# Moving the output sum of a recurrent layer from VectorE to ScalarE and GpSimd, and reordering VectorE's steps

**Trace summary.** How to read it: one execution, slowest core, us unless ns; L and a number is a source line. 1 busy time by engine, 2 the same in 40 slices (tenths; PEclk the granted TensorE clock), 3 DMA queues, 4 the chain that set the end, 5 groups by cost and what they waited for, 6 DMA issues and landing times.

```text
span 388.8 us, 16764 instructions
## 1 busy us (share of the span) xinstructions
PE 377.9 (97%) x5970; PEld 329.0 (85%) x5970; DVE 340.5 (88%) x1314; ACT 260.4 (67%) x696; POOL 207.9 (53%) x678
## 2 busy tenths in 40 slices
PE   7899999999999999999999999999999999999986
PEld 3688888999898989999889999999999898998643
DVE  5558898999899999999999999999999999977985
ACT  3757676676676766766767666767767666666664
POOL 3345566565555655655556555655565556543420
PEclk9989999999999999999999999999999999999999
DMA  7911112234342232533332323343332223210231
GB/s 264 392 37 44 42 43 54 48 83 83 85 83 73 68 45 70 85 84 83 83 83 61 69 54 72 84 83 85 83 82 61 63 59 49 56 43 16 44 83 40
DMA packets 51922, 30.30 MB, mean 78 GB/s; under 512 B 34304, under 2 KB 50816, under 8 KB 51456
## 3 DMA queue, kind: packets, MB, share of 16 engines
q1 hardware_dynamic: 50976, 27.93, 29.4%
q10 hardware_dynamic: 864, 1.31, 1.0%
HBM read 17.17 MB, written 4.19 MB: 55 GB/s over the span
## 4 chain that ended last, share of the span: by engine, by line
PE 86%; DVE 4%; DMA 3%; issue 2%; SPq 2%; POOL 2%; ACT 1%; DVEq 0%; POOLq 0%; ACTq 0%
PE z_bank L1228 27%; PE z_bank L1280 14%; PE down_bank L1405 7%; PE z_bank L1314 7%; PE u_bank L1359 7%; PE g_bank L1359 7%; PE front L1260 7%; PE front L1273 7%; DMA x_in<-x 3%; PE front L1325 2%; PE g_bank L1337 1%; PE g_bank L1344 1%; POOL kept_lo L243 1%; ACT state L445 1%; POOL kept L235 0%
## 5 line engine op out<-in xcount | busy, mean ns | idle before, releaser
L235 POOL TENSOR_TENSOR kept<-state,scaled_gate 128x32 f32<-128x32 f32 x220 | 59.0, 268 | 124.5 <-ACT state L445 123.4
L445 ACT ACTIVATE state<-z_bank 128x32 f32<-128x32 f32 x256 | 50.5, 197 | 98.1 <-PE z_bank L1228 94.2
L1228 PEld LDWEIGHTS z_bank<-kept_hi,a_part 128*128 128x128 f16 x2040 | 83.0, 96 | 23.7 <-DVE kept_hi L793 9.9
L1228 PE MATMUL z_bank<-kept_lo,a_part 128*128 128x16 f16 x2040 | 90.4, 170 | 1.6 <-POOL kept_lo L243 1.0
L1228 PE MATMUL z_bank<-kept_hi,a_part 128*128 128x16 f16 x2040 | 89.3, 170 | 2.1 <-DVE kept_hi L793 1.8
L1228 PEld LDWEIGHTS z_bank<-kept_lo,a_part 128*128 128x128 f16 x2040 | 68.8, 96 | 8.4 <-POOL kept_lo L243 2.2
L243 POOL TENSOR_TENSOR kept_lo<-kept,kept_hi 128x32 f16<-128x32 f32 x220 | 54.4, 247 | 28.1 <-DVE kept_hi L793 15.1
L793 DVE TENSOR_TENSOR kept_hi<-state,scaled_gate 128x32 f16<-128x32 f32 x255 | 49.0, 192 | 18.2 <-ACT state L445 14.8
L1405 PE MATMUL down_bank<-w_q,hq_t 128*128 128x256 bf16 x256 | 55.6, 271 | 0.6 <-ACT hq_t L556 0.5
L521 ACT ACTIVATE silu<-g_bank,gu_step 128x512 f32<-128x512 f32 x64 | 44.0, 687 | 13.5 <-PE g_bank L1359 13.5
L931 DVE TENSOR_TENSOR h<-silu,u_bank 128x256 f32<-128x256 f32 x120 | 49.7, 416 | 0.2
(11 more groups left out here) (112 smaller groups left out, 738.4 us busy)
## 6 DMA issues: line engine op xcount, KB each, us to landing
x_in<-x SPq DMA_DIRECT2D x32, 128.0 KB, 2.3
ctx_in<-ctx_t SPq DMA_DIRECT2D x32, 128.0 KB, 2.3
x_res<-x SPq DMA_DIRECT2D x32, 128.0 KB, 2.1
out<-x_out SPq DMA_DIRECT2D x32, 128.0 KB, 1.7
w_f<-w_gate SPq DMA_DIRECT2D x1, 1024.0 KB, 8.3
w_f<-w_up SPq DMA_DIRECT2D x1, 1024.0 KB, 9.3
w_f<-w_down SPq DMA_DIRECT2D x1, 1024.0 KB, 11.3
hq_t<-hq SPq DMA_TRANSPOSE x30, 3.2
```

What stands on the lines that cost most here:

```text
L235: ops.tensor_tensor(kept[:, :, :], state_before(eng, tile, s), scaled_gate[tile % 2][:, :, s, :], ALU.mult).then_inc(kept_done[s], 1)
L445: nc.scalar.activation(state[tile % 2][:, :, s, :], z[tile % 2][:, :, s, :], ACT.Tanh, scale=z_scale).then_inc(state_done[s], 1)
L1228: last = nc.tensor.matmul(z[tile % 2][:, n, s, :], a_part[part][:, k, n * P:(n + 1) * P], kept_part[:, k, :], start=False, stop=True, skip ...
```

**Timings so far.**

| What | Value |
|---|---|
| time, median of 3 runs | 389.83 us (389.58 to 390.49) |
| profiled execution | 390.61 us, span 388.8 us |
| TensorE (PE) busy | 377.9 us, 97% |
| VectorE (DVE) busy | 340.5 us, 88% |
| ScalarE (ACT) busy | 260.4 us, 67% |
| GpSimd (POOL) busy | 207.9 us, 53% |
| chain that ended last | PE 86%, DVE 4%, DMA 3%, issue 2%, SPq 2%, POOL 2%, ACT 1% |
| PE busy from 200 to 300 us | 100.00 us of 100 |
| granted clock from 200 to 300 us | 1.00 |

**Task.**

```python
def step(carry, xs):                       # over the 256 positions, x layer-normed
    r, state = carry
    r = decay * r + kt * vt                # kt = vt = ctx: a square, then a scan
    inp = (qt * r) @ Wi.T + bi
    gate = sigmoid(inp @ Wg.T + bg)
    blended = gate * state + (1.0 - gate) * inp
    state = tanh(blended @ A.T + inp @ Bm.T)
    out = state @ Wo.T + bo
...
x = x + recurrence(layernorm(x), ctx)      # called x2 in the kernel
y = act_quant(layernorm(x))                # 127 / max|y| per row
h = silu(y @ gate_q.T) * (y @ up_q.T)
x = x + act_quant(h) @ down_q.T            # x_out in the kernel
```

**Change tried.** For the tiles 0 to 24 the output is split as it was for 28 and 29: ScalarE scales the down product into x_out behind the first half of silu, and GpSimd adds x2 behind step 4. The ring of x2 grows to 5 buffers, and the waits follow. On VectorE the output leaves the loop, kept_hi of step 0 moves ahead of the greatest value of h's last quarter, the scan moves from ahead of step 1 to ahead of step 3, and the stats of x take the place of the output.

```diff
-SHARED_OUTPUTS = (TILES - 4, TILES - 3)
+SHARED_OUTPUTS = tuple(range(TILES - 7)) + (TILES - 4, TILES - 3)
+X2_RING = 5
...
+        def scaled_outputs(tile):
+            return sum(t <= tile for t in SHARED_OUTPUTS)
...
             def added_output(tile):
+                if not active(tile):
+                    return
                 after(pool, out_done, tile - 1)
-                pool.wait_ge(down_scaled, tile - SHARED_OUTPUTS[0] + 1)
+                pool.wait_ge(down_scaled, scaled_outputs(tile))
                 xo = x_out[tile % 2]
-                nc.gpsimd.tensor_tensor(xo[:, :], xo[:, :], x2[tile % RING][:, :], ALU.add).then_inc(out_done, 1)
+                nc.gpsimd.tensor_tensor(xo[:, :], xo[:, :], x2[tile % X2_RING][:, :], ALU.add).then_inc(out_done, 1)
...
                 kept_full(pool, nc.gpsimd, p, 4)
                 kept_low(pool, nc.gpsimd, p, 4)
+                added_output(p - 5)
                 kept_full(pool, nc.gpsimd, p, 5)
                 kept_low(pool, nc.gpsimd, p, 5)
...
                 silu_half(p - 2, 0)
+                scaled_output(p - 5)
                 new_state(p, 1)
...
             def residual(tile):
-                after(dve, out_done, tile - RING)
-                nc.vector.tensor_tensor(x2[tile % RING][:, :], wo_ps[tile % 2], x_res[tile % RING][:, :],
+                after(dve, out_done, tile - X2_RING)
+                nc.vector.tensor_tensor(x2[tile % X2_RING][:, :], wo_ps[tile % 2], x_res[tile % RING][:, :],
...
                     clamp_z(p)
-                    max_quarter(p - 3, 3)
                     kept_high(p, 0)
                     prepare(p, 0)
+                    max_quarter(p - 3, 3)
                     max_quarter(p - 3, 2)
                     gate_up_step(p - 2)
                     h_largest(p - 3)
-                    scan(p + 2)
+                    kept_high(p, 1)
                     h_clipped(p - 3)
-                    kept_high(p, 1)
                 kept_here(p, 1)
                 prepare(p, 1)
                 h_inverse(p - 3)
                 h_scaling(p - 3)
-                output(p - 5)
+                norm_stats(p + 3, 1)
                 residual(p - 1)
                 kept_high(p, 2)
                 prepare(p, 2)
-                norm_stats(p + 3, 1)
                 norm_stats(p - 1, 2)
+                down_step(p - 3)
                 norm_mean(p - 1, 2)
-                down_step(p - 3)
+                if p > 0:
+                    scan(p + 2)
                 kept_high(p, 3)
```

More of the change, by code:

```diff
@@ L121, in gated_recurrence_ffn @@
         x_res = ring("x_res", RING, [P, DIM])
-        x2 = ring("x2", RING, [P, DIM])
+        x2 = ring("x2", X2_RING, [P, DIM])
         y = sb("y", [P, DIM])
@@ L807, in norm_stats @@
                     after(dve, x2_done, tile)
-                source = (x_in if n == 1 else x2)[tile % RING]
+                source = x_in[tile % RING] if n == 1 else x2[tile % X2_RING]
                 nc.vector.bn_stats(stats[n - 1][:, :], source[:, :]).then_inc(stats_done[n - 1], 1)
@@ L879, in normed @@
                 after(dve, y_round_done, tile - 1)
-                nc.vector.tensor_scalar(y[:, :], x2[tile % RING][:, :], mv[1][:, 0:1], rstd[1][:, :], ALU.subtract,
+                nc.vector.tensor_scalar(y[:, :], x2[tile % X2_RING][:, :], mv[1][:, 0:1], rstd[1][:, :], ALU.subtract,
                                         ALU.mult).then_inc(y_done, 1)
@@ L977, in down_step @@
                 after(dve, h_clip_done, tile)
-                after(dve, out_done, tile - 2)
+                if tile - 2 in SHARED_OUTPUTS:
+                    dve.wait_ge(down_scaled, scaled_outputs(tile - 2))
+                else:
+                    after(dve, out_done, tile - 2)
                 nc.vector.tensor_scalar(d_step[tile % 2][:, :], h_clip[:, :], 1.0 / QMAX, w_mean[:, 2:3], ALU.mult,
@@ L1022, in output @@
                 nc.vector.scalar_tensor_tensor(x_out[tile % 2][:, :], down_ps, d_step[tile % 2][:, :],
-                                               x2[tile % RING][:, :], ALU.mult, ALU.add).then_inc(out_done, 1)
+                                               x2[tile % X2_RING][:, :], ALU.mult, ALU.add).then_inc(out_done, 1)
             norm_stats(0, 1)
@@ L1398, in down_block @@
                     if tile - 1 in SHARED_OUTPUTS:
-                        pe.wait_ge(down_scaled, tile - SHARED_OUTPUTS[0])
+                        pe.wait_ge(down_scaled, scaled_outputs(tile - 1))
                     else:
```

**Predicted.** It took TensorE to bound the steady part. Step 2's gain of up to 0.12 us a tile, less 0.06 for the scan and 0.03 for GpSimd's sum, left 0.03 to 0.04, about 0.9 us: 388.9 us, range 387.2 to 390.6.

**Effect.** The edit cost 3.0% of the run time.

The change makes the kernel slower: 402.22 us against 389.78 (median of 4 runs each), ratio 1.030, interval 1.0271 to 1.0325. The profiled execution took 402.01 us, with a span of 400.1 us.

The account below looks back on a forecast made before the run.

Parts of the forecast that it names:

- strongest way to slower: GpSimd's sum makes kept of step 5 0.1 us late, the scan takes all step 2's gain: 25 tiles lose 0.06 us each.
- where the gain lies: Step 2: without the output on VectorE and the wait for x2's buffer, kept_hi begins earlier, up to 0.12 us a tile.
- the scan stops 0.06 us of the gain: Between steps 2 and 3: the 0.76 us scan replaces 0.41 us stats, so VectorE reaches step 3's kept_hi near 211.5 us.
- the later scan touches no wait that ends last: Scan moved from ahead of step 1 to ahead of step 3: claimed to touch no wait that ends last; no size given.
- the sum of x_out on GpSimd costs 0.03 us: Ahead of step 5's kept on GpSimd: a 0.73 us sum in a 0.73 us gap makes kept begin 0.03 us late.

**Why the prediction was wrong.**

It forecast 388.9 us, with a range of 387.2 to 390.6, and 0.48 for faster; measured were 402.22 us. Its strongest way to slower, a GpSimd sum slowed by VectorE, stood at 391.3.

**The main cause** is that the new order lets GpSimd's layer norm of the input run over VectorE's scan, and the half-precision share of the state (kept_hi) that step 3 of the recurrence waits for, right behind the scan, is held up until the norm ends. The norm takes 1.08 us in place of 0.56, and the share of step 3 0.37 us in place of 0.19 in the mean. With the norm alone moved ahead of step 2 on GpSimd, and the scan left where the change put it, the kernel took 392.98 us: 9.2 of the 12.4 us came back. Of the 0.36 us a tile that this run gains, 0.28 lie in the steps 3 and 4, which the norm held up, and 0.08 in step 5, where the sum of x_out then met less of the candidate.

**Right: where the gain lies.** The forecast was up to 0.12 us a tile from step 2, by taking the output off VectorE and freeing the buffer of x2. In step 2 kept_hi began 0.24 us after the tanh in place of 0.38, and the step fell from 1.428 to 1.316 us. No run separates the output from the buffer. With the norm and the sum both moved on GpSimd (390.42 us) a tile took 10.88 us against 11.03; some 0.06 us of this 0.15 lie in the steps 1 and 7, where none was forecast.

**Wrong: the scan stops 0.06 us of the gain.** The prediction counted when VectorE gets to kept_hi of step 3. The start was sound: it began 0.28 us after the tanh began, before 0.23. But it then took twice as long. The count went by durations from the kernel before, where the norm did not run beside the scan, and did not ask what GpSimd runs while the scan runs. The step "the later scan touches no wait that ends last" failed here: step 3 lost 0.23 us a tile, step 4 0.06. With the norm and the sum out of the way step 3 took 1.214 us against 1.209 before, so the scan's place by itself cost almost nothing.

**Wrong: the sum of x_out on GpSimd costs 0.03 us.** Its own length was right, 0.73 us. The cost was looked for behind it on GpSimd, where kept of step 5 began 0.27 us after the tanh as before, and fell on VectorE: the candidate (fresh share times input projection) takes 0.69 us beside it, 0.43 alone, and makes kept_hi of step 5 late, 0.19 us a tile. With the sum alone moved behind step 5 the kernel took 397.83 us, step 5 was back at 1.33 us, and nothing appeared in step 6. The way to slower named the same two engines, but with GpSimd as the one that loses.

**Wrong by omission: the start.** The sum was for 25 steady tiles. In tile 0 the same reordering puts the stats of tile 3's x ahead of step 2, and so step 2 behind the wait for that load, which lands near 19 us behind the weights; kept_hi of step 2 moves from 15.95 to 19.54 us. With these stats behind step 2 again in phase 0 alone, the time fell from 390.42 to 387.42 us, the two GpSimd moves being made in both.

The two overlaps do not add up exactly: the norm moved alone gives back 9.2 us, the sum moved alone 4.4, and both together 11.8, since the norm's move by itself already shortens step 5. The tiles 1 to 3 also lost about 1.2 us in the change (30.10 to 64.69 us before, 32.50 to 68.25 with it). In tile 1 the steps 2 and 3 are 0.34 us longer each. In step 2 the timeline shows the stats of x (at 34.17 us) between the weights' rounding and the residual sum, ahead of kept_hi, where before they stood behind it: the output whose time they were to fill is formed only from phase 5 on. With the scan alone put back ahead of step 1, step 3 of tile 1 is as short as before, and step 2 is not. No run moves those stats back in the phases 1 to 4, so that part is read from the timeline and not shown by a run; in the fastest kernel, of 387.42 us, the tiles 1 to 3 still take 0.9 us more than before.

The Trainium skill, page "SBUF — State Buffer", section "SBUF: two separate sides", says that VectorE and GpSimd share a pair of SBUF ports under an exclusive lock, which a VectorE operation takes when it reads two inputs from SBUF, against a GpSimd operation that reads SBUF, and that the other then waits. The trace agrees in kind: the scan, the candidate and kept_hi each read two SBUF inputs and met this, while the sum in its later place ran beside the greatest values of h, which have one, at 0.73 and 0.41 us in the mean.

**What to carry to other kernels.**

Before an operation moves to GpSimd, or moves on VectorE, look at what the other of the two runs at that time: an operation with two SBUF inputs can cost more there than its row says, and the cost may fall on a short link behind it. A move in a software-pipelined loop is to be followed through the first phases as well, where a load of a later tile can stand in the way of an early step. When undoing one part of a reordering, check that what stood around it has not moved too: with the scan alone put back ahead of step 1 the kernel still took 400.02 us, because a greatest value that used to stand ahead of step 0's kept_hi now stood between it and the scan, and step 1 rose from 1.50 to 1.77 us.

**What the runs showed of the hardware.**

An overlap of VectorE and GpSimd delayed a third operation. In the change the scan (206.67 to 207.43 us) and the norm (206.61 to 207.70) ran over each other; the scan kept its 0.76 us, the norm ended 0.27 us after it, and kept_hi, which followed the scan on VectorE, ended at 207.74, just behind the norm. By the rows the norm began 0.06 us ahead of the scan and was still the one that was stretched; no run here shows what decides that. The candidate, 0.43 us alone, also ended 0.27 us after the sum (210.20 and 210.47).

The stall at the start had a second price. Busy time and clock in stretches of 2 us, the changed kernel, from 18 us on (length, busy time of PE, PEld, DVE, ACT and POOL, granted clock of TensorE, share and GB/s of the DMA):

```profile
18.00:20.00 2.00, 0.23 (x8) 0.23 (x8) 0.52 (x2) 0.00 (x0) 0.14 (x1) 0.76 1.10 357
20.00:22.00 2.00, 2.00 (x21) 1.81 (x19) 1.05 (x7) 1.23 (x3) 0.64 (x2) 0.50 0.26 74
22.00:24.00 2.00, 2.00 (x24) 1.45 (x22) 0.77 (x2) 0.65 (x3) 0.29 (x2) 0.50 0.01 4
24.00:26.00 2.00, 2.00 (x24) 1.66 (x24) 0.63 (x1) 0.48 (x2) 1.76 (x3) 0.53 0.00 0
```

and with the norm ahead of step 2, the sum behind step 5 and, in phase 0 alone, the stats of x behind step 2 again:

```profile
18.00:20.00 2.00, 1.34 (x17) 0.93 (x15) 0.60 (x3) 1.23 (x3) 0.00 (x0) 1.00 1.09 365
20.00:22.00 2.00, 2.00 (x34) 1.69 (x34) 1.62 (x8) 1.13 (x4) 0.83 (x3) 1.00 0.33 107
22.00:24.00 2.00, 1.78 (x29) 1.44 (x27) 1.57 (x5) 1.23 (x3) 1.60 (x3) 1.00 0.00 0
24.00:26.00 2.00, 2.00 (x36) 1.84 (x37) 1.26 (x3) 0.55 (x3) 1.19 (x3) 1.00 0.01 4
```

In the first, TensorE has been idle for most of 18 to 20 us, and the clock falls to 0.50 (1.2 GHz) until near 26 us: the steps 3 and 4 of tile 0 take 2.77 us each. In the second it works 1.34 of these 2 us, the clock stays at 1.00 (2.4 GHz), and the same two steps take 2.46 and 1.79 us. The clock of the kernel before lies between them, with 0.58 and 0.56 from 20 to 24 us in its profiled execution, where TensorE worked 0.60 us from 18 to 20. So an operation placed wrongly in phase 0 cost about one step and then, as it seems, part of the clock; how the 3.0 us divide between the two no run isolates. Of the changed kernel's four executions one had a mean granted clock of 1.000 and took 399.43 us, the three others had 0.991 and took 402.01 to 402.55: some 3 us of the loss went with the clock, and the rest stood at the full clock too.
